# A new order of calls on all five engines of a two-layer gated linear attention kernel, with z, v, q, k and the two decay exponentials as calls of their own

## The edit

The loops are replaced by one flat list of calls for each engine. `project_gv` becomes `project_z` and `project_v`, `project_qk` becomes `project_q` and `project_k`, `decays` becomes `decay_exp_q` and `decay_exp_k`, so that other calls may stand between the parts. The work of each call is unchanged; all 22 `keep_clock` matmuls are gone, some waits are moved or changed, and `mean_square(5)` writes its result to `pO` instead of `pC`. The diff, cut to its core:

```diff
--- before.py
+++ after.py
...
         def ends_layer(g):
 
-            return G0 - 3 <= g < G0 or g >= NG - 2
+            return G0 - 2 <= g < G0 or g >= NG - 2
...
                 if g >= NF:
                     sp.wait_ge(r_done, g - NF + 1)
+                if g == NF or g == G0:
+                    sp.wait_ge(lo_ready, LN0 + g // G0)
...
             load_x(2)
             load_x(3)
-            load_group(1)
+            load_group(1); load_group(2)
             sp.wait_ge(q_zeroed, 2)
-            spread_q(0)
-            load_group(2)
-            spread_q(1)
-            load_group(3)
+            spread_q(0); spread_q(1); load_group(3); spread_q(2); spread_q(3); load_group(4); spread_q(4); spread_q(5)
+            load_group(5); load_group(6); spread_q(6); spread_q(7); spread_q(8); load_group(7); spread_q(9)
             sp.dma_start(XRES[:, :], xres).then_inc(xres_in, DMA)
-            for kh in range(2, KH0):
-                spread_q(kh)
-                if kh == NF:
-                    sp.wait_ge(lo_ready, LN0)
-                if kh % 2 == 0 and NF <= kh // 2 + 2 < G0:
-                    load_group(kh // 2 + 2)
-
-            sp.wait_ge(lo_ready, LN0 + 1)
-            load_group(G0)
-            for g in range(G0 + 1, NG):
-                load_group(g)
-            for p in range(HEADS0, len(PIECES)):
-                sg = PIECES[p][0] % G0 // PG
-                rows, r = slice(PIECES[p][0] % PG * C, (PIECES[p][-1] % PG + 1) * C), slice(sg * S, (sg + 1) * S)
-                sp.wait_ge(y_ready, p + 1)
-                sp.dma_start(out[rows, r], Z[rows, r]).then_inc(z_stored, DMA)
+            spread_q(10); spread_q(11); spread_q(12); spread_q(13); spread_q(14); spread_q(15); load_group(8); load_group(9)
+            load_group(10); load_group(11); load_group(12); load_group(13); load_group(14); load_group(15); store_rows(4)
+            store_rows(5); store_rows(6); store_rows(7); store_rows(8)
...
-            def decays(kh):
-
+            def decay_exp_q(kh):
...
+
+            def decay_exp_k(kh):
+                act.wait_ge(c_done, kh + 1)
                 if kh > 1:
                     act.wait_ge(ki_ready, kh - 1)
                 nc.scalar.activation(ek[kh % 2][:], pC[:], ACT.Exp, scale=-1.0).then_inc(ek_ready, 1)
...
+            square_x(0); square_x(1); log_x(0); exp_x(0); log_x(1); exp_x(1); split_hi(0); copy_hi(0); split_hi(1)
+            gate_exp(0); square_x(2); gate_log(0); copy_hi(1); log_x(2); gate_exp(1); gate_log(1); copy_v(0); exp_x(2)
+            decay_exp_q(0); decay_exp_k(0); gate_exp(2); copy_v(1); gate_log(2); square_x(3); decay_exp_q(1); decay_exp_k(1)
+            gate_exp(3); copy_v(2); gate_log(3); decay_exp_q(2); decay_exp_k(2); log_x(3); gate_exp(4); exp_x(3); gate_log(4)
...
+            copy_v(15); exp_x(4); log_ms(6); square_o(7); factor(6); last_sigmoid(7); log_ms(7); factor(7); split_hi(4)
+            square_x(5); log_x(5); square_x(6); exp_x(5); log_x(6); exp_x(6); split_hi(5); split_hi(6); copy_hi(2)
+            square_x(7); gate_exp(16); gate_log(16); copy_v(16); gate_exp(17); gate_log(17); decay_exp_q(16); decay_exp_k(16)
+            copy_v(17); log_x(7); gate_exp(18); exp_x(7); gate_log(18); split_hi(7); decay_exp_q(17); decay_exp_k(17)
+            copy_v(18); gate_exp(19); exp_r(8); copy_r(8); decay_exp_q(18); gate_log(19); decay_exp_k(18); square_o(8)
...
             def copy_gate_weight(n, bank):
                 dve.wait_ge(wg_done[n], 1)
+                if n == 1:
+                    dve.wait_ge(head_done[0], 1)
+                    dve.wait_ge(head_done[1], 1)
                 nc.vector.tensor_copy(Wraw[n][:, 0, :], bank[:, 0:P]).then_inc(wraw_ready[n], 1)
...
+            center(0); center(1); prepare_norm(0); copy_gate_weight(0, pC); weights_hi(0); weights_lo(0); norm_x(0); norm_x(1)
+            split_lo(0); copy_lo(0); center(2); split_lo(1); cap_gate(0); copy_lo(1); prepare_head(0, pHead[0]); max_gate(0)
+            split_gate_hi(0); prepare_norm(1); split_gate_lo(0); prepare_head(1, pHead[1]); prepare_sums(0)
+            copy_gate_weight(1, pO); cap_gate(1); max_gate(1); split_gate_hi(1); center(3); decay_q(0); cap_gate(2)
+            decay_k(0); max_gate(2); split_gate_hi(2); decay_q(1); decay_k(1); cap_gate(3); norm_x(2); max_gate(3); decay_k(2)
+            decay_q(2); split_gate_hi(3); cap_gate(4); mask_scores(0, 0); max_gate(4); cap_exp_r(0); split_gate_hi(4)
...
+            weights_lo(1); out_r(6); cap_exp_r(7); mask_scores(7, 0); mask_scores(7, 1); factor_log(6); norm_x(4); out_r(7)
+            store(1); last_silu(7); center(5); last_out(7); split_lo(4); store(2); store(3); center(6); norm_x(5); norm_x(6)
+            center(7); split_lo(5); split_lo(6); copy_lo(2); cap_gate(16); max_gate(16); split_gate_hi(16); split_gate_lo(16)
+            cap_gate(17); max_gate(17); split_gate_hi(17); decay_q(16); decay_k(16); cap_gate(18); norm_x(7); max_gate(18)
+            mask_scores(8, 0); split_lo(7); split_gate_hi(18); decay_q(17); mask_scores(8, 1); cap_exp_r(8); cap_gate(19)
+            decay_k(17); max_gate(19); out_r(8); split_gate_hi(19); mask_scores(9, 0); cap_exp_r(9); decay_q(18); cap_gate(20)
+            factor_log(8); decay_k(18); max_gate(20); mask_scores(9, 1); cap_gate(21); split_gate_hi(20); mask_scores(10, 0)
+            decay_k(19); max_gate(21); decay_q(19); out_r(9); decay_k(20); split_gate_hi(21); cap_exp_r(10)
...
-            def project_gv(kh):
+            def project_z(kh):
...
                 last.then_inc(z_done, 1)
+
+            def project_v(kh):
+                n = layer(group_of(kh))
                 if kh > 0:
                     pe.wait_ge(v_ready, kh)
...
-            def project_qk(kh):
-                n = layer(group_of(kh))
+            def project_q(kh):
                 if kh > 0:
                     pe.wait_ge(qi_ready, kh)
-                project(pQ[:, 0:S // 2 if kh < KH0 else S], n, queries(kh), "q").then_inc(q_done, 1)
+                project(pQ[:, 0:S // 2 if kh < KH0 else S], layer(group_of(kh)), queries(kh), "q").then_inc(q_done, 1)
+
+            def project_k(kh):
                 if kh > 0:
                     pe.wait_ge(ki_ready, kh)
-                project(pK, n, tokens(kh), "k").then_inc(k_done, 1)
+                project(pK, layer(group_of(kh)), tokens(kh), "k").then_inc(k_done, 1)
 
...
-                if g == G0 - 1:
-                    pe.wait_ge(msln_ready, G0 - 2)
...
             def scores1(g, x):
 
                 kh = halves_of(g)[0]
+                if x == 0:
+                    pe.wait_ge(qi_ready, kh + 1)
+                    pe.wait_ge(ki_ready, kh + 1)
+                pe.wait_ge(at_ready, 2 * g + x)
...
                 if not ends_layer(g):
                     pe.wait_ge(o_r_ready, g + 1)
-                elif ends_layer(g - 1):
-                    pe.wait_ge(msln_ready, g)
-                    if g == G0 - 2:
-                        pe.wait_ge(r_raw_ready, G0)
-                elif g < G0:
-                    pe.wait_ge(ek_ready, KH0)
-                else:
-                    pe.wait_ge(qi_ready, NKH)
...
+            pe.wait_ge(x_in[0], DMA)
+            mean_x(0)
+            pe.wait_ge(x_in[1], DMA)
+            mean_x(1); var_x(0); multiply_gate(0, pC); var_x(1)
+            pe.wait_ge(x_in[2], DMA)
+            pe.wait_ge(xln_ready, 1)
+            mean_x(2); multiply_head(0, pHead[0]); multiply_gate(1, pO)
             pe.wait_ge(w_ready[0], 1)
+            project_z(0); project_v(0); multiply_head(1, pHead[1]); var_x(2); project_z(1)
             pe.wait_ge(tri_ready[0], 1)
+            pe.wait_ge(wraw_ready[0], 1)
             sum_gate(0, 0)
+            pe.wait_ge(x_in[3], DMA)
+            pe.wait_ge(xln_ready, 3)
+            pe.wait_ge(wraw_ready[1], 1)
+            pe.wait_ge(e_ready[0], 1)
+            pe.wait_ge(e_ready[1], 1)
+            mean_x(3); project_q(0); project_k(0); project_z(2); project_v(1); project_v(2); sum_gate(1, 0); project_q(1)
+            project_k(1); project_z(3); var_x(3); project_q(2); sum_gate(2, 0); project_k(2); project_v(3); project_z(4)
+            scores0(0, 0); project_r(0, 3); project_q(3)
+            pe.wait_ge(xln_ready, 4)
+            scores0(0, 1); sum_gate(3, 1); project_v(4); project_z(5); project_k(3); sum_gate(4, 1); attend0(0, 0)
+            attend0(0, 1); scores0(1, 0); project_z(6); project_v(5); project_k(4); project_r(1, 5); project_v(6)
+            scores0(1, 1); project_q(4); project_z(7); sum_gate(5, 2); project_v(7); project_q(5); mean_square(0)
+            project_k(5); sum_gate(6, 2); project_z(8); project_v(8); attend0(1, 0); attend0(1, 1); project_q(6)
+            project_r(2, 7); project_k(6); project_z(9); scores0(2, 0); scores0(2, 1); sum_gate(7, 3); project_k(7)
+            project_q(7); project_z(10); sum_gate(8, 3); mean_square(1); project_v(9); project_r(3, 9); project_k(8)
```

(202 more changed lines are left out.)

175 lines of the change are left out of this document (36 added, 139 removed).

## What the kernel has to compute

```python
u = layernorm_over_channels(x) * gamma + beta
f = unfold(u, 2)                               # tokens of 64 numbers: two neighbours of 32 channels
q, k, v, r = f @ Wq * Dk**-0.5, f @ Wk, f @ Wv, f @ Wr
gc = cumsum_in_chunk(log_sigmoid(f @ Wg1 @ Wg2) / 32)
A = tril((q * exp(gc)) @ (k * exp(-gc)).T)     # 4 heads; chunks of 32, with a state carried over chunks
o = A @ v                                      # intra and inter chunk together
o = o / sqrt(mean(o * o, -1) + eps) * gn * (r * sigmoid(r))
y = deconv1d(o @ Wo, ct_w) + ct_b + x          # layer 0: result y; layer 1: the same on y, result z
```

## The kernel as it stood

| | us |
|---|---|
| time before, median of 3 runs (lowest, highest) | 200.28 (199.38, 201.79) |
| the profiled execution: its own time | 201.35 |
| its span on the profiled, slowest core | 199.2 |
| spans of the 8 cores | 194.2 to 199.2 |
| PE busy | 169.2 (85%) |
| DVE busy | 159.7 (80%) |
| ACT busy | 134.8 (68%) |
| POOL busy | 50.8 (25%) |

### Its profile

One profiled execution on the slowest core, in us unless ns is written; L12 is line 12 of the kernel. 1 busy time (PEld: TensorE's weight loads), 2 busy tenths in 40 slices (PEclk: granted clock), 3 DMA queues, 4 the chain that ended last, 5 costly groups with the idle time before them and its releaser, 6 DMA issues.

```text
span 199.2 us, 5941 instructions; the slowest of 8 cores (194.2 to 199.2 us)
## 1 busy us (share of the span) xinstructions
PE 169.2 (85%) x2308; PEld 119.8 (60%) x2308; DVE 159.7 (80%) x272; ACT 134.8 (68%) x257; POOL 50.8 (25%) x49
## 2 busy tenths in 40 slices
PE   1896678849999989898999957989799999999941
PEld 1565465637786868676456636867566766764620
DVE  2748987796779898989887695587888988987995
ACT  2259577973688787878456577647669669766760
POOL 8400023112214242424222020020222422521330
PEclk9999999995899999999999999999999999999995
DMA  5900213452213241311101001110010010000101
GB/s 112 267 22 15 38 30 64 81 143 58 39 28 62 49 71 41 70 40 29 30 24 26 3 2 19 52 27 16 14 28 23 10 26 3 0 5 0 56 13 40
DMA packets 21595, 8.34 MB, mean 42 GB/s; under 512 B 17280, under 2 KB 20448, under 8 KB 21568
## 3 DMA queue, kind: packets, MB, share of 16 engines
q1 hardware_dynamic: 20976, 7.27, 16.3%
q10 hardware_dynamic: 416, 0.35, 0.7%
q0 software_dynamic: 176, 0.35, 0.7%
HBM read 2.52 MB, written 0.52 MB: 15 GB/s over the span
## 4 chain that ended last, share of the span: by engine, by line
PE 48%; DVE 18%; issue 13%; ACT 7%; DMA 7%; SPq 4%; DVEq 1%; ACTq 0%
PE pAO L1076 8%; PE pAO L1092 4%; PE pAO L1109 4%; PE pAO L1046 4%; ACT gln L437 3%; DVE Z L792 2%; PE pQK L999 2%; PE pAO L1065 2%; DMA Qbd<-QI 2%; SPq L306 2%; PE pQK L1000 2%; DVE ki L723 2%; PE pC L1032 2%; PE pAO L1126 2%; DVE gcap L681 2%
## 5 line engine op out<-in xcount | busy, mean ns | idle before, releaser
L352 POOL TENSOR_TENSOR gate_lo<-gate,gate_hi 128x512 f16<-128x512 f32 x22 | 26.3, 1197 | 106.9 <-DVE gate_hi L695 106.9
L360 POOL TENSOR_TENSOR og<-o_r,fac 128x512 f32<-128x512 f32 x14 | 18.4, 1314 | 34.5 <-issue 17.6
L688 DVE SCALAR_TENSOR_TENSOR gate<-pGV,gln 128x512 f32<-128x512 f32 x24 | 16.6, 691 | 11.2 <-ACT gln L437 10.8
L1046 PE MATMUL pAO<-Qbd,ki 128*64 128x128 f32 x256 | 18.4, 288 | 3.7 <-DMA Qbd<-QI 3.0
L731 DVE TENSOR_TENSOR AT<-pAO,CONST 128x1024 f32<-128x1024 f32 x16 | 19.5, 1218 | 1.3 <-PE pAO L1046 1.2
L737 DVE TENSOR_TENSOR AT<-pAO,CONST 128x1024 f32<-128x1024 f32 x16 | 19.5, 1218 | 0.5 <-PE pAO L1076 0.5
L437 ACT ACTIVATE gln<-gcap 128x512 f32<-128x512 f32 x24 | 15.2, 634 | 6.9 <-DVE gcap L681 6.9
L1076 PEld LDWEIGHTS pAO<-QI,ki 32*128 32x128 f32 x256 | 15.5, 186 | 6.6 <-issue 5.4
L986 PE MATMUL pGV<-Whi,F 128*128 128x128 f16 x96 | 14.1, 227 | 6.1 <-DVE gate L688 2.7
L1046 PEld LDWEIGHTS pAO<-Qbd,ki 128*64 128x64 f32 x256 | 14.4, 142 | 7.9 <-DMA Qbd<-QI 3.1
L1076 PE MATMUL pAO<-QI,ki 32*128 32x128 f32 x256 | 18.6, 283 | 0.2 <-issue 0.2
(11 more groups left out here) (139 smaller groups left out, 425.8 us busy)
## 6 DMA issues: line engine op xcount, KB each, us to landing
Qbd<-QI SPq DMA_DIRECT2D x64, 32.0 KB, 1.9
X<-in_x SPq DMA_DIRECT2D x4, 260.0 KB, 6.6
F<-U0hi SPq DMA_DIRECT2D x14, 64.0 KB, 2.4
F<-U0lo SPq DMA_DIRECT2D x14, 64.0 KB, 2.4
XRES<-in_xres SPq DMA_DIRECT2D x1, 512.0 KB, 6.1
F<-U1hi SPq DMA_DIRECT2D x14, 32.0 KB, 1.9
F<-U1lo SPq DMA_DIRECT2D x14, 32.0 KB, 1.9
Wraw<-in_proj ACTq DMA_DIRECT2D x1, 256.0 KB, 8.5
```

Of the source, the lines that this page charges most:

```text
L352: nc.gpsimd.tensor_tensor(gate_lo[kh % 2][:], gate[kh % 2][:], gate_hi[kh % 2][:], ALU.subtract).then_inc(gate_lo_ready, 1)
L360: nc.gpsimd.tensor_tensor(og[:, g % PG, :], o_r[g % 2][:], fac[:], ALU.mult).then_inc(og_ready, 1)
L1046: a = nc.tensor.matmul(pA[w * WIN:(w + 1) * WIN, x, j * H * OWN:(j + 1) * H * OWN], ki[kh % NK][:, line * WIN:(line + 1) * WIN], Qbd[g % 2 ...
```

## Forecast, written ahead of the run

The prediction took TensorE to bound both layers, with VectorE nearly as full in layer 0. Its sum was 200.3 - 4 (start) - 2.5 (layers) - 0.5 (turn) + 1.5 (new waits) = 194.8 us, range 189.5 to 201.5 us.

## Measured

New time over old: 0.9282, so faster.

| | before | after |
|---|---|---|
| time, median (lowest, highest), us | 200.2 (199.38, 201.79) | 186.0 (185.76, 186.25) |
| the profiled execution's own time, us | 201.35 | 186.25 |
| span of the slowest core, us | 199.2 | 184.5 |
| spans of the eight cores, us | 194.2 to 199.2 | 181.6 to 184.5 |

The ratio is 0.9282, 95% interval 0.9223 to 0.9341: 14.2 us less. The forecast was 194.8 us, with a range down to 189.5.

What follows compares the result with a forecast made beforehand.

Steps and rivals of the forecast that it cites:

- its premise that inside the layers little idle time was left: Layers 0 and 1: TensorE and VectorE nearly full, so a new order can win little idle or low-clock time there.
- 2.5 us of filled waits: In the layers: 2.3 us of o_r waits and 3.5 us of gate-sum issue gaps filled in part, -2.5 us.
- 1.5 us for new ones: Finer order: new waits where one engine's list runs ahead of another, +1.5 us.
- The start: Start of layer 0: most of TensorE's 3.0 us wait for q's spread and the slow-clock stretch go, -4 us.
- The feared loss of the clock: At the turn: without keep-clock matmuls the clock falls for some 2.5 us; part of the slower case, chance 0.18.
- The prediction's guess that their going wins 0.5 us: At the turn: unread keep-clock matmuls have 1.84 us in the chain; perhaps 0.5 us comes back.
- The rival of 206 us: Clock falls at the turn, plus 0.5 us new waits in each of 16 groups, 8 us; slower by over 1%: 0.18.

## Afterwards

### Why the prediction was wrong

It foresaw a faster kernel and sized the gain at 5.5 us; 14.2 us were measured. The step that failed is its premise that inside the layers little idle time was left, because TensorE was busy 9.29 and VectorE 9.21 us in 10. It gave the layers a net gain of 1.0 us (2.5 us of filled waits, less 1.5 us for new ones). Removing nothing but VectorE's waits for GpSimd from the kernel before won 4.0 us, about 2.8 of them inside layer 0; and the turn and layer 1 gave about 4 us, where it had 0.5. A busy share was read as work: VectorE is busy 8.3 us less in the kernel after with the same 272 instructions. The causes follow, each with its run. The intervals of the single runs are 1 to 1.6 us wide to either side, so shares of 2 us and less are rough.

- **The start, 5.1 us (3.7 to 6.4).** With the new order up to the first scores alone, and the old order behind it, the kernel took 0.9745 of the time before (195.9 us). The prediction gave 4 us for this. With the old start in front of the new order it took 194.5 us, so the same start is worth 7.8 us there: the shares depend on the order in which they are taken. The place was right; the reason was so in part. It took the wait for q's spread and the slow clock behind it as the cost. That stretch, 3.0 us of waiting and then 5 us at the clock 0.50, is found in full on the slowest core alone; the other seven have the clock 1.00 there. It goes with that core's span, 4.0 us above the median span before and 1.1 us after. Even so the wait for the spread did not go: on the slowest core it is 2.6 us in three parts. On the median core the first scores are masked 8.4 us earlier with the new start, of which 4.2 us are left at group 0's output. Some 1.2 us of the start the prediction had not seen at all: a 128x2 operation that VectorE ran first took 3.0 to 3.6 us beside GpSimd's memsets and held up the first x chunk until 7.28 us. With it, and the second layer's weights, put back at the start of the new kernel that took 187.7 us; by ratio that is 2.3 us lost, by the median core's last mark 0.1 us, so what this item costs in the new kernel stays open.
- **VectorE's waits for GpSimd inside layer 0, about 2.8 us.** The kernel before, with nothing changed but that operation moved behind two others and GpSimd's `gated_out` held until VectorE's two caps are done, took 0.9799 of its time (195.7 us): 4.0 us (2.5 to 5.5), of which 1.2 is the start. Of VectorE's 9.21 busy us in 10, 0.7 us in each of four groups was waiting inside a record, 1.12 us for an operation that takes 0.42 us; and TensorE's missing 0.7 us was that same wait, handed on. It is also the 2.3 us (four times, 0.7 at the longest) of waits for o_r that the prediction had in its rows and took as gaps to be filled by finer calls. With the collisions taken out of the old order these waits are 0 and 0.2 us on the two cores read.
- **The rest of layer 0, about 2.4 us.** With layer 0 wholly new and turn and layer 1 old the kernel took 0.9485 of its time (189.4 us), 5.2 us less than with the start alone; 2.8 of these are the collisions, which the new order doesn't have. The marks of the median core show where the remainder lies. Group 0's output comes 1.7 us earlier than in the run with the start alone (41.4 against 43.1 us). From there to the end of layer 0 that run takes 63.4 us, where the kernel before takes 61.8: the second layer's weights were prepared there, in 1.5 us of VectorE's time. The old order with the collisions taken away takes 59.3 us for this stretch, layer 0 in the new order 59.1 and the kernel after 60.0. So nothing shows that calls placed between the halves' parts win time behind group 0's output.
- **Turn and layer 1, about 4 us** (0.9485 to 0.9282), where the prediction had 0.5 us and a share of the waits. By the medians over the cores 1.5 us are won from the end of layer 0 to layer 1's first output (26.9 to 25.4 us) and 0.8 us in layer 1 (49.4 to 48.6 us); the remainder lies in the slowest core's distance from the others, and its cause is open. The 3.5 us of issue gaps before the gate's sums all lay in layer 1. With the turn and layer 1 in the old order they stand there still, as seven waits for GpSimd's `gate_lo`, 3.1 us in all, and they are gone in the kernel after; the median core's layer 1 is shorter by only 0.8 us.
- **The feared loss of the clock** was no threat: with the 22 keep-clock matmuls put back the kernel took 186.01 us, the same. The prediction's guess that their going wins 0.5 us isn't shown either.
- **The lists are one thing.** The old DMA queue list in the new kernel takes 206.5 us, and the new one in the old kernel 202.6: the gain belongs to no single engine's list.

The waits of the finer order's own, priced at 1.5 us, did come: from 50 to 100 us TensorE waits 2.8 us for spreads and loads on the slowest core. By the marks the new order is 0.7 us slower behind group 0's output than the old one without its collisions (60.0 against 59.3 us), though a mark doesn't tell how much other work is done by then. The rival of 206 us assumed two full engines that wait for each other in turn; in the kernel before VectorE was not full.

### What to carry to other kernels

A busy share over 90% on VectorE is a limit only if its records have the lengths that they have alone: compare each operation's mean with its shortest, and look at what GpSimd runs beside the long ones, before an order is called tight. Compare the cores as well: a costly stretch of the slowest core may be its own. A wait inside a record shows in no list of waits. When the start of a program is judged, count what all engines have done by a given time and not how early one output comes, and change the lists of all engines together, the DMA queue's with them.

### What the runs showed of the hardware

- A VectorE `tensor_scalar` from SBUF to SBUF in f32 that starts while a GpSimd operation runs ended 0.28 us behind a `tensor_tensor` and 0.04 us behind two memsets, whatever its own size: 1.12 us instead of 0.42 us for 128x512, and 3.17 us instead of 0.16 us for 128x2. `mask_scores`, which reads one operand from PSUM, took 1.22 us beside `gate_lo`, and 1.22 us is its mean over all 32 calls. A `scalar_tensor_tensor` with two inputs in SBUF took 1.39 us instead of 0.75 us beside `gated_out`. By the Trainium skill, SBUF — State Buffer, "SBUF: two separate sides", the lock concerns VectorE operations in a mode that uses two ports, and those with two inputs in SBUF when the GpSimd operation reads SBUF; these rows agree.
- A stretch of 5 us at the granted clock 0.50 cost nothing that could be measured at the turn: with the matmuls that held it at 1.00 the kernel took 186.01 us, without them 186.0 us.
